# Moving weight products and lane masks from a preparation stage into the first layer of a graph network kernel

### What is the reference?

```python
def _gat_layer(x, src, dst, W, a_src, a_dst, b):       # L = 2 layers, H = 4 heads, D = 96
    h = (x @ W).reshape(N, H, D)
    alpha_src = jnp.einsum('nhd,hd->nh', h, a_src)
    alpha_dst = jnp.einsum('nhd,hd->nh', h, a_dst)
    e = leaky_relu(alpha_src[src] + alpha_dst[dst], 0.2)
    m = segment_max(e, dst); p = exp(e - m[dst])
    alpha = p / (segment_sum(p, dst)[dst] + 1e-16)
    return segment_sum(h[src] * alpha[:, :, None], dst).mean(axis=1) + b

h = maximum(_layernorm(x), 0.0)
x = x + gat(h)          # two of the layers above, each with batch norm, relu and residual
h = maximum(_layernorm(x), 0.0)
x = x + mlp_layer(h, edge_attr, src, dst)
```

### Which lines change?

The preparation keeps the ids, the unit matrix and `K.prev_last`. A class `Late` holds the rest: its weight loads are still issued by ScalarE in the preparation and its two blank fills are done there; the lane loads are issued by SyncE in chunk 1 of `first_layer` behind the loads of x, the weight products and the masks are formed by VectorE in chunk 0 between the node statistics and the edge statistics, and TensorE's small products stand ahead of its chunk loop. SyncE's wait before the shifted ids is for one blank fill and not three. `K.prev_b`, which nothing reads, is left out with its product and its mask. `Late` is a stage with its own semaphores around the preparation and the first layer, so that one more clearing of semaphores and barrier ends it.

```diff
+class Late:
+    def load_lanes(self, sp, K):
+        sp.wait_ge(self.blanks, 2)
+        for h in range(H):
+            o = h * CHUNKS
+            for out, in_ in ((self.lane_d[o:o + CHUNKS, :], K.dst.rearrange("(b e) -> b e", b=CHUNKS)),
+                             (self.lane_n[o:o + last, :], K.dst[1:1 + last * EDGES_C].rearrange("(b e) -> b e", b=last)),
+                             (self.lane_n[o + last:o + CHUNKS, 0:EDGES_C - 1], dst1[:, last * EDGES_C + 1:E]),
+                             (self.lane_p[o:o + 1, 1:EDGES_C], dst1[:, 0:EDGES_C - 1]),
+                             (self.lane_p[o + 1:o + CHUNKS, :],
+                              K.dst[EDGES_C - 1:E - 1].rearrange("(b e) -> b e", b=last))):
+                sp.dma_start(out, in_).then_inc(self.lanes_in, 16)
+    def weights(self, dve, go, K):
+        dve.wait_ge(self.weights_in, self.loads)
+        for l in range(LAYERS):
...
+    def lanes(self, dve, go, K, bank):
+        dve.wait_ge(self.lanes_in, 16 * 5 * H)
...
+        dve.wait_ge(self.turned, 2)
...
-def prepare(nc, K, A):
+def prepare(nc, K, A, late):
...
-            sp.wait_ge(blanks, 3)
+            sp.wait_ge(blanks, 1)
...
-            sp.wait_ge(lanes_in, n_loads[lanes_in])
...
-            dve.wait_ge(pe_s, 1)
-            go.step(nc.vector.memset(K.prev_b[:, :], -1.0))
-            go.step(nc.vector.tensor_copy(K.prev_b[:, 1:EDGE_TILES], mlp0[0:D, 200:399]))
-            dve.wait_ge(lanes_in, n_loads[lanes_in])
...
@@ first_layer, SyncE
                 dma_rows(sp, flat(x_in[b][:, :, :]), x_nodes[c], x_loaded[b])
+                if isinstance(c, int) and c == 1:
+                    late.load_lanes(sp, K)
@@ first_layer, VectorE
                 ln[NODE].statistics(dve, x_in[b], c)
                 if not first(c):
                     normalise(EDGE, c - 1, 1 - b)
+                if isinstance(c, int) and c == 0:
+                    late.weights(dve, go, K)
+                    late.lanes(dve, go, K, logit[1])
                 wait(dve, gathered[b], i * (16 * TILES) + 16 * TILES)
@@ first_layer, TensorE
+            late.turn(pe, K, logit[1])
             over_chunks(pe, body)
@@ build
-            prepare(nc, K, A)
-            first_layer(nc, K, A)
+            with Stage(nc, "late") as st2:
+                late = Late(nc, st2)
+                prepare(nc, K, A, late)
+                first_layer(nc, K, A, late)
```

More of the change, by code:

```diff
@@ L116, in bc, with __init__, load_weights, load @@
     return ap.broadcast_to(shape)
-def prepare(nc, K, A):
+class Late:
+    def __init__(self, nc, st):
+        self.nc = nc
+        sb, sem = st.sb, st.sem
+        self.att = [[sb(f"att_{s}{l}", [D, HD]) for s in ("src", "dst")] for l in range(LAYERS)]
+        self.prod = sb("prod", [D, HD])
+        self.lane_d, self.lane_n, self.lane_p = (sb(n, [LANES, EDGES_C], i32) for n in ("lane_d", "lane_n", "lane_p"))
+        self.allf, self.allb = sb("allf", [LANES, 1]), sb("allb", [LANES, 1])
+        self.b1p, self.b1r = sb("b1p", [D, 2]), sb("b1r", [D, 2, P])
+        self.weights_in, self.lanes_in, self.blanks, self.steps = (
+            sem(n) for n in ("weights_in", "lanes_in", "blanks", "steps"))
+        self.weights_ready, self.flags_ready, self.turned = (sem(n) for n in ("weights_ready", "flags_ready", "turned"))
+        self.loads = 0
+    def load_weights(self, act, K, A):
+        def load(out, in_):
+            act.dma_start(out, in_).then_inc(self.weights_in, 16)
+            self.loads += 16
+        for l in range(LAYERS):
+            load(K.w[l][0:D, :], A["L0_gnn_W"][l, :, :])
+            for s, name in enumerate(("L0_gnn_att_src", "L0_gnn_att_dst")):
+                load(self.att[l][s][:, :], bc(A[name][l:l + 1, :, :].rearrange("l h d -> l (h d)"), [D, HD]))
+            load(K.bias[l][:, :], A["L0_gnn_bias"][l:l + 1, :].rearrange("l d -> d l"))
+            load(K.gamma[l][:, :], A["L0_gnn_gamma"][l:l + 1, :].rearrange("l d -> d l"))
+            load(K.beta[l][:, :], A["L0_gnn_beta"][l:l + 1, :].rearrange("l d -> d l"))
+        load(K.w1[:, :], A["L1_gnn_W1"])
+        load(K.w2[0:D, :, :], A["L1_gnn_W2"].rearrange("(k p) n -> p k n", k=2))
+        load(K.w2[D:D + 1, 0, :], A["L1_gnn_b2"].rearrange("(a n) -> a n", a=1))
+        for k in range(2):
+            load(K.b1[:, k:k + 1], A["L1_gnn_b1"][k * D:(k + 1) * D].rearrange("(p a) -> p a", a=1))
+        load(K.b2b[:, :], bc(A["L1_gnn_b2"].rearrange("(a n) -> a n", a=1), [P, D]))
+        load(K.eps1[:, :], bc(A["L1_gnn_eps"].rearrange("(a n) -> a n", a=1), [P, 1]))
+    def load_lanes(self, sp, K):
+        dst1 = K.dst.rearrange("(a n) -> a n", a=1)
+        last = CHUNKS - 1
+        sp.wait_ge(self.blanks, 2)
[8 more added lines that the diff above has]
+                sp.dma_start(out, in_).then_inc(self.lanes_in, 16)
+    def blank_lanes(self, dve):
+        self.nc.vector.memset(self.lane_n[:, :], -1).then_inc(self.blanks, 1)
+        self.nc.vector.memset(self.lane_p[:, :], -1).then_inc(self.blanks, 1)
+    def weights(self, dve, go, K):
+        nc = self.nc
+        dve.wait_ge(self.weights_in, self.loads)
+        for l in range(LAYERS):
+            for k, s in ((0, 0), (1, 1), (2, 0)):
+                go.step(nc.vector.tensor_tensor(self.prod[:, :], K.w[l][0:D, :], self.att[l][s][:, :], ALU.mult))
+                go.step(nc.vector.tensor_reduce(K.w_att[l][:, k * H:(k + 1) * H],
+                                                self.prod[:, :].rearrange("p (h d) -> p h d", h=H), AX.X, ALU.add))
+            go.step(nc.vector.tensor_scalar(K.w[l][0:D, :], K.w[l][0:D, :], 1.0 / H, None, ALU.mult))
+            go.step(nc.vector.tensor_reduce(K.w_bar[l][:, :], K.w[l][0:D, :].rearrange("p (h d) -> p d h", h=H),
+                                            AX.X, ALU.add))
+        go.step(nc.vector.tensor_scalar(K.eps1[:, :], K.eps1[:, :], 1.0, None, ALU.add))
+        go.step(nc.vector.tensor_scalar(self.b1p[:, :], K.b1[:, :], 0.0, None, ALU.max))
+        nc.vector.tensor_copy(self.b1r[:, :, :], bc(self.b1p[:, :].unsqueeze(2), [D, 2, P])).then_inc(self.weights_ready, 1)
+    def lanes(self, dve, go, K, bank):
+        nc = self.nc
+        dve.wait_ge(self.lanes_in, 16 * 5 * H)
+        go.step(nc.vector.tensor_tensor(K.cont_f[:, :], self.lane_d[:, :], self.lane_p[:, :], ALU.is_equal))
+        go.step(nc.vector.tensor_tensor(K.cont_b[:, :], self.lane_d[:, :], self.lane_n[:, :], ALU.is_equal))
+        go.step(nc.vector.tensor_scalar(K.tail[:, :], K.cont_b[:, :], -1.0, 1.0, ALU.mult, ALU.add))
+        go.step(nc.vector.tensor_scalar(K.pen_f[:, :], K.cont_f[:, :], BIG, -BIG, ALU.mult, ALU.add))
+        go.step(nc.vector.tensor_reduce(self.allf[:, :], K.cont_f[:, :], AX.X, ALU.min))
+        nc.vector.tensor_reduce(self.allb[:, :], K.cont_b[:, :], AX.X, ALU.min).then_inc(self.flags_ready, 1)
+        dve.wait_ge(self.turned, 2)
+        go.step(nc.vector.tensor_copy(K.all_f[:, :], bank[0:1, 0:LANES]))
+        go.step(nc.vector.tensor_copy(K.all_b[:, :], bank[0:1, LANES:2 * LANES]))
+        go.step(nc.vector.tensor_scalar(K.all_pen[:, :], K.all_f[:, :], BIG, -BIG, ALU.mult, ALU.add))
+        go.step(nc.vector.tensor_tensor(K.mlp_empty[:, :], bank[0:P, 2 * LANES:2 * LANES + D], K.b2b[:, :], ALU.add))
+    def turn(self, pe, K, bank):
+        nc = self.nc
+        pe.wait_ge(self.weights_ready, 1)
+        for k in range(2):
+            last = nc.tensor.matmul(bank[0:P, 2 * LANES:2 * LANES + D], lhsT=self.b1r[:, k, :], rhs=K.w2[0:D, k, :],
+                                    start=(k == 0), stop=(k == 1))
+        last.then_inc(self.turned, 1)
+        pe.wait_ge(self.flags_ready, 1)
+        nc.tensor.transpose(bank[0:1, 0:LANES], self.allf[:, :], K.eye[0:LANES, 0:LANES])
+        nc.tensor.transpose(bank[0:1, LANES:2 * LANES], self.allb[:, :], K.eye[0:LANES, 0:LANES]).then_inc(self.turned, 1)
@@ L122, in prepare @@
+def prepare(nc, K, A, late):
     with Stage(nc, "prep") as st:
         sb, bank, sem = st.sb, st.bank, st.sem
-        att = [[sb(f"att_{s}{l}", [D, HD]) for s in ("src", "dst")] for l in range(LAYERS)]
-        prod = sb("prod", [D, HD])
         raw = [sb(f"raw_{n}", [100, 2, P], i32) for n in ("src", "dst", "next")]
@@ L129, in prepare @@
         gap, tail_c = sb("gap", [P, EDGE_TILES]), sb("tail_c", [P, EDGE_TILES])
[L130 to L144, removed]
+        cols, rows = bank("cols"), bank("rows")
+        ids_in, blanks, made, dve_s, colsem, eye_s, flags_ready, sel_ready, cols_used, pool_mask = (
+            sem(n) for n in ("ids_in", "blanks", "made", "dve_steps", "cols_ready", "eye_s", "flags_ready", "sel_ready",
+                             "cols_used", "pool_mask"))
@@ L145, in prepare @@
         dst1 = K.dst.rearrange("(a n) -> a n", a=1)
+        IDS = 5
         block = st.enter_context(nc.Block())
-        n_loads = {}
         @block.sync
         def _(sp):
-            def load(out, in_, sem):
-                sp.dma_start(out, in_).then_inc(sem, 16)
```

(49 more changed lines are left out.)

### Where does the old version spend its time?

One profiled execution on the slowest core, in us unless ns is written; L12 is line 12 of the kernel. 1 busy time (PEld: TensorE's weight loads), 2 busy tenths in 40 slices (PEclk: granted clock), 3 DMA queues, 4 the chain that ended last, 5 costly groups with the idle time before them and its releaser, 6 DMA issues. The chain is left out here.

```text
span 3269.9 us, 47063 instructions
## 1 busy us (share of the span) xinstructions
PE 2176.3 (67%) x11574; PEld 1689.5 (52%) x11574; DVE 2100.0 (64%) x5563; ACT 1380.6 (42%) x3837; POOL 1904.9 (58%) x1549
## 2 busy tenths in 40 slices
PE   0365765761999965677787189997554443389984
PEld 0364655650666645677677156665522221367763
DVE  3565565647999966222222789997756766498892
ACT  0222222320666630343443156664055555376772
POOL 1777777730677640766562047765088885057777
PEclk9766666665999988667676599998976666587887
DMA  2476676741444458999999044444888885999981
GB/s 61 122 200 179 178 198 172 195 144 27 127 128 138 132 127 182 250 286 276 268 283 262 1 130 130 139 124 117 205 193 194 197 193 148 208 214 214 215 175 24
DMA packets 197476, 552.23 MB, mean 169 GB/s; under 512 B 109677, under 2 KB 117070, under 8 KB 178188
## 3 DMA queue, kind: packets, MB, share of 16 engines
q1 hardware_dynamic: 105638, 487.36, 56.6%
q0 software_dynamic: 89600, 62.77, 9.9%
q10 hardware_dynamic: 2150, 1.09, 0.2%
HBM read 344.39 MB, written 211.20 MB: 170 GB/s over the span
## 5 line engine op out<-in xcount | busy, mean ns | idle before, releaser
L790 POOL DMA_INDIRECT out_rows<-aggr_out_row,aggr_index x400 | 504.7, 1262 | 255.4 <-issue 159.8
L457 POOL DMA_INDIRECT first_pairs<-in_x,first_index x400 | 484.6, 1212 | 134.9 <-issue 116.1
L884 ACT ACTIVATE aggr_prod<-aggr_dst_v,aggr_alpha_c 125x96 f32<-125x96 f32 x1600 | 413.5, 341 | 292.1 <-PE aggr_dst_v L917 288.4
L1413 POOL DMA_INDIRECT out<-edges_final,edges_index x200 | 278.1, 1391 | 196.2 <-issue 169.7
L914 PE MATMUL aggr_src_v<-all_w_heads,aggr_xT 125*125 125x384 f32 x800 | 336.7, 503 | 19.9 <-DMA aggr_xT<-pairT 17.2
L1209 POOL DMA_INDIRECT nodes_src_row<-out_rows,nodes_index x200 | 302.5, 1512 | 73.8 <-issue 55.3
L1080 POOL DMA_INDIRECT second_row_edge<-out_rows,second_index x200 | 291.7, 1458 | 73.7 <-issue 55.3
L917 PE MATMUL aggr_dst_v<-all_w_heads,aggr_xT 125*125 125x384 f32 x800 | 325.4, 489 | 0.0
L1220 PE MATMUL nodes_dense<-nodes_resT,all_w_bar 96*96 96x500 f32 x200 | 143.1, 889 | 198.8 <-DMA nodes_resT<-x1T 198.8
L558 PE MATMUL first_turned<-all_eye,first_norm_node 125*96 125x125 f32 x400 | 97.8, 411 | 266.0 <-DVE first_norm_node L364 264.4
L846 DVE TENSOR_TENSOR aggr_prod<-aggr_src_v,aggr_alpha_c 125x384 f32<-125x384 f32 x400 | 222.1, 555 | 45.9 <-PE aggr_src_v L914 22.3
(11 more groups left out here) (235 smaller groups left out, 5593.2 us busy)
## 6 DMA issues: line engine op xcount, KB each, us to landing
aggr_xT<-pairT SPq DMA_DIRECT2D x40, 937.5 KB
norm_row<-out_rows SPq DMA_DIRECT2D x40, 840.0 KB
aggr_dst_row<-in_dst SPq DMA_DIRECT2D x40, 610.4 KB
h0T<-first_normT_node SPq DMA_DIRECT2D x20, 937.5 KB
pairT<-first_normT_edge SPq DMA_DIRECT2D x20, 937.5 KB, 13.1
second_resT_node<-h0T SPq DMA_DIRECT2D x20, 937.5 KB
second_resT_edge<-pairT SPq DMA_DIRECT2D x20, 937.5 KB
x1T<-second_resT_node SPq DMA_DIRECT2D x20, 937.5 KB
```

What stands on the lines that cost most here:

```text
L457: pool.indirect_dma_start(pairs[b][:, j, :], None, A["x"], bass.IndirectOffsetOnAxis(index[b][:, j:j + 1], 0)).then_inc(gathered[b], 16)
L790: pool.indirect_dma_start(K.out[l][:, :], bass.IndirectOffsetOnAxis(index[b][:, j:j + 1], 0), out_row[b][:, j, :], None, bounds_check=N - ...
L884: last = nc.scalar.activation(prod[q][:, H + h, :], dst_v[s][0:P, h * D:(h + 1) * D], ACT.Copy, scale=alpha[b][:, H + h, j:j + 1])
L1413: pool.indirect_dma_start(K.y[:, :], bass.IndirectOffsetOnAxis(index[p][:, j:j + 1], 0), final[p][:, j, :], None, bounds_check=N - 1, oob_ ...
```

### How fast was the old version?

| what | value |
|---|---|
| median of 3 runs | 3257.03 us (3252.26 to 3260.71) |
| profiled execution, its own time | 3271.64 us |
| its span in the trace | 3269.9 us |
| busy PE, DVE, ACT, POOL | 67%, 64%, 42%, 58% of the span |
| gathers of the first layer (POOL L457) | 400 of 1212 ns, 484.6 us busy; 134.9 us idle before them, 116.1 of it issue |
| VectorE from 15 to 44 us | 0.91 us busy |
| VectorE from 44 to 64 us | 17.37 us busy |

### What did the forecast say?

Bounds: VectorE's chain in the preparation, then GpSimd's gathers in the first layer. Of 51 us gained at the start, some 23 go to GpSimd standing and about 1 to a stage end: 27 us less, 3230 us, range 3213 to 3246.

### Did it help?

Change in run time: -1.3%.

The change makes the kernel faster. The median is 3214.8 us (3211.03 to 3223.35, 4 runs) against 3255.7 us for the kernel before (3252.26 to 3260.71, 4 runs); the ratio is 0.9868 with a 95% interval of 0.9835 to 0.9901, so it saves 43 us (32 to 54, the ratio and its ends times 3255.7); the two medians themselves lie 40.9 us apart.

A forecast was written before the change was run, and what follows sets the result against it.

The forecast's parts named there:

- the extra stage end: Stage end added by the change: claimed to cost about 1 us.
- the start: End of preparation: ids land about 2 us earlier, first layer starts near 13 us instead of 64, 51 us less.
- who gives some of it back: First layer: GpSimd stands some 23 us before chunk 2, released at about 99 us; of 51 us 28 are left.
- the landing of the lists: Lane lists behind two loads of x: some 39 us plus what the gathers take, landing at 70 us.
- the products are free: Chunk 0 of the first layer: the weight products (10 us) hide in VectorE's wait for the lists.
- why the lists are slow: Lane list loads: 26 GB/s, DMA engines 6% busy, about one engine of sixteen, so they can't be hurried.

### Why was the prediction right on the side and short on the size?

**The cause of the gain.** The kernel is faster because the preparation, a stage that everything else waits for, became 51.0 us shorter. The first layer gave 14.9 us of that back in one new wait, its gathers 1 us, and the extra stage end 0.7 us. That leaves 34.4 us at the end of the first layer, where the prediction had 27.

**Right: the start.** The prediction said that the first layer would start near 13 us instead of 64, with one blank fill instead of three letting the ids land about 2 us earlier. The preparation ended at 12.8 us instead of 63.8, and the first use of the ids came at 6.30 us instead of 8.47.

**Right: who gives some of it back.** It said that GpSimd bounds the first layer and would stand before its third chunk (chunk 2), because VectorE waits for the lane lists before it may treat the edge rows of the first chunk. That is the one new wait of the first layer, 14.9 us. With the masks moved behind the last chunk it was gone, though the lists were as slow as before: the last gather was issued at 637.6 us, against 654.2 us in a second trace of the changed kernel, and the kernel took 3203.8 us against 3220.0.

**Wrong in size: the landing of the lists.** The step "some 39 us after the two loads, plus what the gathers take on that engine; I put their landing at 70 us" was mis-sized. VectorE had them at 62.96 us. In the kernel before they had taken 38.8 us from the first issue (4.89 to 43.68), in the changed kernel 48.4 us (14.59 to 62.96). So the two loads of x ahead of them and all the gathers beside them cost 10 us together, where a landing at 70 us leaves about 16 for them (70 - 14.6 - 39). GpSimd began its third chunk at 91.3 and not at 99 us, stood 14.9 and not 23 us, and so 35 us were left at the last gather instead of 28.

This is 7 to 8 us of the miss and not all of it. The time, 3214.8 us, is 15 us under the 3230 us named and just inside the range; 43 us off 3255.7 would be 3212.7, just under it. What the medians give beyond the 34.4 us of the two stages is not explained by any step.

**Right: the products are free, the extra stage end is small.** It said that the 10 us of weight products would hide in the wait for the lists. With them put back into the preparation the lists landed and the third chunk began 9.9 us later, and the last gather was issued 8.8 us later; the medians, 3231.5 us against 3220.0 for the changed kernel on the same chip, go the same way. The extra stage end cost 0.7 us against an estimate of 1.

**Half right: why the lists are slow.** It read from a DMA share of 6% that about one engine of sixteen carried them, which agrees with what followed, and concluded "so they can't be hurried", which was wrong. Eight of the twenty loads have 19 rows. With each cut in 16 and 3 rows, the same bytes were there at 39.3 instead of 63.0 us, 8.5 instead of 1.6 of their packets of 5000 bytes were under way at a time, the 14.9 us were gone, and the kernel took 3203.8 us. The Trainium skill, "DMA: Bandwidth & Descriptors", section "Why a DMA increments its semaphore by 16 and not by 1", says that a DMA uses the largest number of engines up to 16 that divides the slowest dimension of both sides; 19 has only 1, 16 has 16. The traces agree, by the landing times and the packets under way; how many engines one load had is in no row here.

**What the traces can't give.** The two comparisons gave 43 us (32 to 54) and, repeated, 40 us (29 to 52, 1 - 0.9876 and the ends of its interval times 3256.35); the plain differences of the medians are 40.9 and 36.4 us. Both intervals hold the 34.4 us. The further 20 us between the first two traces, in a batch norm and in the edge stage, were not shown to be due to the change: the kernel before took 92.1 us instead of 101.6 for that batch norm when traced again, and the edge stage took 472.8 and 493.5 us in two traces of the changed kernel and 483.3 and 490.8 us in two of the kernel before. Whether a few microseconds of the 43 come from elsewhere stays open.

### What carries over to other kernels?

Work that waits for a slow load costs its whole wait in a serial stage; moved into a stage that another engine bounds, it costs only what it makes that engine stand. So ask in which order the engine that carries it must do things: put it behind what releases the bounding engine (here behind the last chunk, which gave 16 us more), not in front of it. And where loads crawl at a DMA share near one sixteenth, look at the row counts: 19 rows cut in 16 and 3 were worth as much as moving the masks behind the last chunk, 3203.8 us each.

### What did the runs show of the hardware?

- The number of rows in a load set how fast it went. From 25 to 35 us of the kernel before, when almost nothing but the list loads moved, they went at 26 GB/s and a DMA share of 0.06. In the changed kernel, with the 92.8 KB loads of 19 rows cut in 16 and 3, the lists landed 23.7 us earlier beside the same gathers, the DMA share from 20 to 30 us was 1.05 instead of 0.58, and 8.5 instead of 1.6 of their 5000-byte packets were under way at a time.
- Slow loads held up the engine that issued them. In the changed kernel the first list load took SyncE 0.38 us to issue and the eleventh 7.03 us (at 20.65 us); all twenty were issued by 42.8 us. With the loads of 19 rows cut, all 28 were issued by 24.6 us.
- A gather nearly kept its rhythm next to the crawling lists: in its first two chunks GpSimd was busy 49.11 us in the changed kernel and 48.59 us in the kernel before with 40 gathers, 1.23 against 1.21 us each, with gaps of 0.30 us in both.
- The end of the first layer depends on the clock that TensorE is granted in its last 36 us: 0.64 in the first trace of the kernel before and 0.50 in the second, a mean between 1.2 and 2.4 GHz against 1.2 GHz, and 8.3 us between the two ends for the same program. TensorE was busy 25.64 and 34.25 of these 36 us.
